# Score products packed into two full-depth products and one of 17 rows, in an attention layer on one core

**Trace summary.** The page is one execution under the profiler, slowest core; times in us unless marked ns, Lnnn a source line. Parts: engine busy times, 40 slices in busy tenths (PEclk is TensorE's granted clock), DMA queues, the critical chain, the costliest instruction groups (busy, mean ns, idle before and its releaser), DMA issues. The chain is left out here.

```text
span 4183.6 us, 54140 instructions
## 1 busy us (share of the span) xinstructions
PE 4031.9 (96%) x17552; PEld 2782.6 (67%) x17552; DVE 1918.8 (46%) x2504; ACT 1761.9 (42%) x1908; POOL 1878.7 (45%) x782
## 2 busy tenths in 40 slices
PE   6999999999978999999999999999999999998999
PEld 5889898888965555555555555555555555546887
DVE  5222213222116655555555555555555555643332
ACT  3212112121125555555555555555555555541111
POOL 1000000000005777777777777777777777770000
PEclk9999999999988999999999999999999999998999
DMA  5333423423245544444444444454455444425554
GB/s 199 133 117 122 147 102 136 143 100 140 100 129 130 124 122 121 121 121 121 121 121 121 121 121 124 124 126 124 124 124 123 123 123 121 115 59 184 198 191 155
DMA packets 446019, 540.51 MB, mean 129 GB/s; under 512 B 237871, under 2 KB 288047, under 8 KB 444813
## 3 DMA queue, kind: packets, MB, share of 16 engines
q1 hardware_dynamic: 445964, 539.79, 45.1%
HBM read 312.02 MB, written 227.26 MB: 129 GB/s over the span
## 5 line engine op out<-in xcount | busy, mean ns | idle before, releaser
L746 DVE TENSOR_REDUCE half_max<-aux 128x1 f32<-128x512 f32 x1504 | 1011.5, 688 | 924.2 <-PE aux L843 904.3
L634 POOL TENSOR_TENSOR prob_sum<-prob_sum,prob 128x1024 f32<-128x1024 f32 x576 | 1380.6, 2430 | 20.8 <-POOL q_lo L476 18.4
L696 ACT ACTIVATE prob<-ps_s 128x1024 f32<-128x1024 f32 x768 | 782.4, 1026 | 827.8 <-PE ps_s L867 793.9
L878 PE MATMUL ps_o<-prob,v 128*64 128x512 f32 x3072 | 743.6, 605 | 0.0
L843 PE MATMUL aux<-k_hi,q_hi 128*128 128x512 f32 x1504 | 579.1, 410 | 3.9 <-DVE half_max L746 3.9
L609 POOL MEMSET offs<- 128x128 f32 x1 | 0.2, 205 | 1197.7 <-POOLq L66 1197.7
L867 PE MATMUL ps_s<-q_hi,k_hi 128*128 128x512 f32 x1536 | 500.6, 407 | 17.7 <-ACT prob L696 17.7
L631 POOL TENSOR_TENSOR prob_sum<-prob 128x1024 f32<-128x1024 f32 x96 | 227.4, 2389 | 593.7 <-PE aux L893 563.7
L867 PE MATMUL ps_s<-q_max,k_lo 128*128 128x512 f32 x1536 | 481.4, 395 | 0.0
L867 PE MATMUL ps_s<-q_lo,k_hi 128*128 128x512 f32 x1536 | 478.3, 392 | 0.0
L346 PE MATMUL ps_qkv<-x_hi,w_hi 128*128 128x512 f32 x1152 | 450.1, 391 | 9.2 <-issue 9.2
(11 more groups left out here) (82 smaller groups left out, 4677.2 us busy)
## 6 DMA issues: line engine op xcount, KB each, us to landing
rel_d<-offs SPq DMA_DIRECT2D x96, 512.0 KB, 2.9
q_hi_d<-out_slots SPq DMA_DIRECT2D x96, 256.0 KB, 2.1
q_lo_d<-out_slots SPq DMA_DIRECT2D x96, 256.0 KB, 2.3
k_hi_d<-out_slots SPq DMA_DIRECT2D x96, 256.0 KB, 2.1
k_lo_d<-out_slots SPq DMA_DIRECT2D x96, 256.0 KB, 2.3
v_d<-out_slots SPq DMA_DIRECT2D x128, 192.0 KB, 2.1
qp<-q_hi_d SPq DMA_DIRECT2D x48, 512.0 KB, 6.3
qp<-q_lo_d SPq DMA_DIRECT2D x48, 512.0 KB, 7.9
```

Source lines behind the costliest of these rows:

```text
L634: nc.gpsimd.tensor_tensor(prob_sum[:, e, :], prob_sum[:, e, :], prob[:, e, kb % SLOTS, :], ALU.add).then_inc(sums[e], 1)
L696: nc.scalar.activation(prob[:, e, kb % SLOTS, :], ps_s[:, e, :], ACT.Exp).then_inc(exp_done, 1)
L746: nc.vector.reduce_max(half_max[:, t:t + 1], aux[:, (t % 2) * HALF:(t % 2 + 1) * HALF], AX_X).then_inc(max_done, 1)
L878: mm = nc.tensor.matmul(ps_o[own[e], cols], v[s][:, kb, own[e]], prob[:, e, kb % SLOTS, cols], start=(kb == 0), stop=(kb == KB - 1))
```

**Timings so far.**

| what | value |
|---|---|
| measured, median of 3 | 4185.65 us |
| the profiled execution: its own time, its span | 4185.69 us, 4183.6 us |
| TensorE matmul busy | 4031.9 us, 96% of the span |
| TensorE weight load busy | 2782.6 us, 67% |
| VectorE busy | 1918.8 us, 46% |
| ScalarE busy | 1761.9 us, 42% |
| GpSimd busy | 1878.7 us, 45% |
| in 1250 to 3700 us (attention): TensorE, VectorE, ScalarE, GpSimd busy | 2384.22, 1446.89, 1409.92, 1812.04 of 2450 us |
| in the same stretch: DMA engines' mean busy share, rate | 0.49, 122 GB/s |
| granted TensorE clock in the same stretch | 0.99 of full speed |

**Computes.**

```python
q5 = q.reshape(Bb, NH, H, W, HD)
rel_h_attn = jnp.einsum('bnhwc,hkc->bnhwk', q5, rel_h)      # rel_h[h, k] = rel_pos_h[h - k + 31]
rel_w_attn = jnp.einsum('bnhwc,wkc->bnhwk', q5, rel_w)
bias = rel_h_attn[..., :, None] + rel_w_attn[..., None, :]
scores = jnp.einsum('bnqd,bnkd->bnqk', q, k) * scale + bias.reshape(Bb, NH, L, L)
attn = jax.nn.softmax(scores, axis=-1)
out = jnp.einsum('bnqk,bnkd->bnqd', attn, v)
out = out @ proj_w.T + proj_b                               # x + out is returned
```

**Modification.** Per key step and head, three products of 128 rows become two. `k_split` holds k's high part twice (rows 0 to 63 and 64 to 127) against `q_split` with q's high and low parts; `k_mixed` holds k's low part and one-hot rows for w twice, against `q_mixed` with q's high part and the high and low parts of the w offsets. The h offsets and the maxima move into a third product (`local_scores`) of 17 rows: 8 rows of h offsets high, 8 low, one for the maximum, laid out at partitions 0, 32, 64 and 96 for the two heads and two halves of the queries, four matmuls that write four different PSUM banks. It opens each step, and comes at the end of the step before. The maximum tiles get operands of their own (`q_max`, `k_max`), loaded apart. The h offsets are split into high and low when they are copied from PSUM, and both parts are stored; the w offsets are split after the load. The loads are grouped anew: `load_local` is 16 transfers a pair, `load_max_rows` is 16 in place of 2. GpSimd no longer splits offsets, the copy of the output from PSUM goes from ScalarE to VectorE, the denominators take four matmuls of 32 columns each, the maximum tiles move to steps 2 to 6, and the weights of the output projection are loaded and split in the last pair.

```diff
...
-        q_hi = two("q_hi", [P, 2, T], F32R)
-        q_lo = two("q_lo", [P, 2, T], F32R)
-        q_max = two("q_max", [P, 2, T], F32R)
-        k_hi = two("k_hi", [P, 2, T], F32R)
-        k_lo = two("k_lo", [P, 2, T], F32R)
+        q_split = two("q_split", [P, 2, T], F32R)
+        q_mixed = two("q_mixed", [P, 2, T], F32R)
+        k_split = two("k_split", [P, 2, T], F32R)
+        k_mixed = two("k_mixed", [P, 2, T], F32R)
...
+        q_local = two("q_local", [P, NVAR, HALF], F32R)
+        k_local = sb("k_local", [P, 2 * P], F32R)
...
-        TILE_AT = ((), (), (4, 5, 6, 7)) + 3 * ((0, 2, 3, 5, 6, 7),) + ((0, 2, 4, 6, 7), (0, 2, 4, 5, 6))
+        TILE_AT = ((), (), (2, 3, 4, 4)) + 4 * ((0, 0, 1, 2, 3, 4, 4),) + ((),)
...
+            def load_scores(n, s):
+                both = lambda src: src[n].rearrange("(e p) t -> p e t", e=2)
+                sp.dma_start(words(q_split[s][own[0], :, :]), both(q_hi_d)).then_inc(scores_in, 16)
+                sp.dma_start(words(k_split[s][own[0], :, :]), both(k_hi_d)).then_inc(scores_in, 16)
+                sp.dma_start(words(q_split[s][own[1], :, :]), both(q_lo_d)).then_inc(scores_in, 16)
+                sp.dma_start(words(k_split[s][own[1], :, :]), both(k_hi_d)).then_inc(scores_in, 16)
+                sp.dma_start(words(q_mixed[s][own[0], :, :]), both(q_hi_d)).then_inc(scores_in, 16)
+                sp.dma_start(words(k_mixed[s][own[0], :, :]), both(k_lo_d)).then_inc(scores_in, 16)
+            def load_w_high(n, s):
+                sp.wait_ge(w_hi_done, 2 * (n + 1))
+                sp.dma_start(words(q_mixed[s][w_rows, :, :]), words(q_max[s][w_rows, :, :])).then_inc(w_in, 16)
...
             def store_offs(n, s):
                 for e in range(2):
                     sp.wait_ge(offs_out, 8 * n + 4 * (e + 1))
-                    sp.dma_start(rel_scratch[s, e], offs[:, e, :]).then_inc(offs_stored, 16)
-            def load_rel(n, s):
-                sp.wait_ge(offs_stored, 32 * (n + 1))
-                for a, rows in enumerate((h_rows, w_rows)):
-                    for e in range(2):
-                        src = bass.AP(rel_scratch.tensor, ((2 * s + e) * P + a * D) * T, [[T, HS], [T + WS, HS], [1, WS]])
-                        sp.dma_start(rel[rows[e], :].rearrange("p (a b) -> p a b", b=WS), src).then_inc(rel_in, 16)
+                    h_pairs = rel_scratch[s, e, 0:P].rearrange("(i low) t -> low i t", low=2)
+                    sp.dma_start(h_pairs[0], offs[own[0], e, :]).then_inc(offs_stored, 16)
+                    sp.dma_start(rel_scratch[s, e, P:], offs[own[1], e, :]).then_inc(offs_stored, 16)
+                    sp.wait_ge(h_lo_out, 4 * n + 2 * (e + 1))
+                    sp.dma_start(h_pairs[1], offs_low[own[0], e, :]).then_inc(offs_stored, 16)
+            def shifted(s, e, first, dims, more=0):
+                return bass.AP(rel_scratch.tensor, ((2 * s + e) * (P + D) + first) * T + more, dims)
+            def load_max_operands(n, s):
+                sp.dma_start(words(q_max[s][own[0], :, :]), q_hi_d[n].rearrange("(e p) t -> p e t", e=2)).then_inc(max_in, 16)
+                sp.dma_start(words(k_max[s][own[0], :, :]), k_hi_d[n].rearrange("(e p) t -> p e t", e=2)).then_inc(max_in, 16)
+            def load_h_high(n, s):
+                sp.wait_ge(offs_stored, 96 * (n + 1))
+                for e in range(2):
+                    src = shifted(s, e, 0, [[2 * T, HS], [2 * T + WS, HS], [1, WS]])
+                    sp.dma_start(words(by_row(q_max[s][top_rows, e, :])), src).then_inc(max_in, 16)
+            def load_w(n, s):
+                for e in range(2):
+                    src = shifted(s, e, P, [[T, WS], [T + HS, WS], [1, HS]])
+                    sp.dma_start(w_raw[:, e, :].rearrange("p (a b) -> p a b", b=HS), src).then_inc(w_in, 16)
+            def load_local(n, s):
+                for g in range(4):
+                    e, half = g // 2, g % 2
+                    rows = slice(32 * g, 32 * g + LOCAL - 1)
+                    for var in range(NVAR):
+                        src = shifted(s, e, 2 * 8 * var, [[T, LOCAL - 1], [2 * T + WS, HS // 2], [1, WS]], half * HS // 2 * (2 * T + WS))
+                        sp.dma_start(words(by_row(q_local[s][rows, var, :])), src).then_inc(local_in, 16)
             def load_max_rows(n, s):
                 sp.wait_ge(max_t_done, n + 1)
-                for e in range(2):
-                    dst = words(q_max[s][max_row[e], e, :]).rearrange("p (a b) -> p a b", b=P)
-                    sp.dma_start(dst, words(mx_t[e * KB:(e + 1) * KB, :])).then_inc(max_rows_in, 16)
+                for g in range(4):
+                    row = 32 * g + LOCAL - 1
+                    for var in range(NVAR):
+                        dst = words(q_local[s][row:row + 1, var, :]).rearrange("p (a b) -> p a b", b=P)
+                        sp.dma_start(dst, words(mx_t[4 * g:4 * g + 4, :])).then_inc(max_rows_in, 16)
...
             def pair(n, s):
                 if before(n, NIT - 1):
                     if positive(SCORES * n):
                         sp.wait_ge(s_done, SCORES * n)
-                    load_high(n + 1, 1 - s)
-                if before(n, NIT - 2):
-                    store_offs(n + 2, s)
-                if before(n, NIT - 1):
-                    load_low(n + 1, 1 - s)
+                    load_scores(n + 1, 1 - s)
+                    load_w_high(n + 1, 1 - s)
+                    load_local(n + 1, 1 - s)
                     if positive(KB * n):
                         sp.wait_ge(pv_done, KB * n)
                     load_v(n + 1, 1 - s)
+                if before(n, NIT - 2):
+                    sp.wait_ge(tile_done, TILES * (n + 1))
+                    load_max_operands(n + 2, s)
+                    store_offs(n + 2, s)
+                if before(n, NIT - 3):
+                    load_qp(n + 3)
+                if before(n, NIT - 2):
+                    load_h_high(n + 2, s)
+                    sp.wait_ge(w_lo_done, 2 * (n + 2))
+                    load_w(n + 2, s)
                 if positive(n):
                     reshape_denominators(n - 1)
                 if positive(n - 1):
                     store_o(n - 2)
...
                 for kb in range(1, KB):
-                    if kb in (3, 4) and before(n, NIT - 1):
-                        for e in range(2):
-                            pool.wait_ge(sums[e], (KB - 1) * n + kb - 1)
-                        low_rows(n + 1, 1 - s, kb - 3)
                     for e in range(2):
                         pool.wait_ge(exp_done, SCORES * n + 2 * kb + e + 1)
                         if kb == 1:
...
+            def copy_offs(n, c):
+                e, half = c // 2, c % 2
+                act.wait_ge(offs_done, 4 * n + c + 1)
+                if half == 0 and positive(n):
+                    act.wait_ge(offs_stored, 96 * n)
+                cols = slice(half * HALF, (half + 1) * HALF)
+                nc.scalar.activation(offs[own[0], e, cols].bitcast(F32R), aux[own[0], cols], ACT.Identity).then_inc(offs_out, 1)
+                nc.scalar.activation(by_column(offs[own[1], e, :])[:, half * HS // 2:(half + 1) * HS // 2, :],
+                                     by_row(aux[own[1], cols]), ACT.Identity).then_inc(offs_out, 1)
+            def w_high(n, s):
+                act.wait_ge(w_in, 16 * (3 * n + 2))
+                if positive(n - 1):
+                    act.wait_ge(tile_done, TILES * (n - 1))
                 for e in range(2):
-                    nc.scalar.activation(q_max[s][own[e], e, :], words(q_hi[s][own[e], e, :]), ACT.Identity).then_inc(q_copied, 1)
...
+                more = before(n, NIT - 2)
                 for kb in range(KB):
-                    for e in range(2):
-                        if kb == 0 and before(n, NIT - 2):
-                            copy_offs(n + 2, (e,))
-                        exp(n, kb, e)
-                    if kb == 0 and positive(n):
-                        copy_output(n - 1)
-                    if kb == 0 and before(n, NIT - 2):
-                        copy_offs(n + 2, (2, 3))
+                    exp(n, kb, 0)
+                    if kb == 1 and more:
+                        copy_offs(n + 2, 2)
+                    exp(n, kb, 1)
+                    if kb == 0 and more:
+                        copy_offs(n + 2, 0)
+                        copy_offs(n + 2, 1)
+                    if kb == 1 and more:
+                        copy_offs(n + 2, 3)
                     if kb == 1 and positive(n):
                         copy_denominators(n - 1)
...
+                    if kb == 1 and isinstance(n, int) and n == 0:
+                        w_high(1, 1)
+                    if kb == 5 and more:
+                        w_high(n + 2, s)
...
+            def h_low(n, c):
+                e, half = c // 2, c % 2
+                cols = slice(half * HALF, (half + 1) * HALF)
+                dve.wait_ge(offs_out, 8 * n + 2 * c + 1)
+                if half == 0 and positive(n):
```

(181 more changed lines are left out.)

248 lines of the change are left out of this document (103 added, 145 removed).

**After the run.** The edit cost 21.8% of the run time.

The changed kernel took 5098.63 us (median of 4, 5094.52 to 5104.85) against 4185.94 us before: 1.2181 times as long, with a 95% interval of 1.2165 to 1.2198.

The account below looks back on a forecast made before the run. TensorE bound at 51.4 us a pair would fall to about 49, then SyncE's issues bound: with waits for maxima 58 us a pair, 6.5 us more over 46 pairs, about 300 us; forecast 4450 us, range 4200 to 4750.

Parts of the forecast that it names:

- The 16 loads of the maxima: Before the next pair's first score product: 11 us of issue on SyncE, TensorE waits 8 to 10 us in every pair.
- TensorE's own work: TensorE's matmuls per pair: fall by some 4 us from 51.4 us; about 49 us with waits at the tiles.
- its own terms, 3.4 and 0.9 us off and 2.5 us on: TensorE per pair: fewer score matmuls, narrower denominators (half of 1.9 us back), waits for VectorE of 0.5 us in five steps.
- The group of four 17-row products: TensorE's new score matmuls: 0.5 us for each of eight groups if the four overlap, 4 us in all.
- The crowded tiles: Seven maximum tiles per step: VectorE needs 4.8 us against 3.5 us of matmuls; TensorE waits perhaps 0.5 us in five steps.
- SyncE as the next bound: SyncE's issues become the bound: 16 local loads add 10 to 15 us, total near 50 us a pair.
- the w offsets that block ScalarE: Loads of w offsets may come too late for ScalarE's split in step 5, blocking the exponentials; no size given.

**Why the prediction was wrong.**

I forecast a slower kernel, 4450 us with 4200 to 4750, and it took 5098.63 us. The direction and most terms of the sum were right; one whole wait of TensorE, which cost about half of the loss, was missing.

In pairs: I took 58 us for a pair of heads, and a pair took 70.9 us. Of the 12.9 us between them the missing wait (VectorE and TensorE held up by the late denominators) is 10.1 us, the lower clock behind it 1.7 us, and the lower clock behind the other wait 2.4 us, while that other wait was 1.2 us shorter than the 9 us that I had taken. The stated 4450 us is also not quite the recorded sum, which with 300 us on top of 4186 us gives about 4485 us; the miss is far larger than that.

**The main cause.** The changed kernel is slower because TensorE stands still twice in every pair of heads, and SyncE's one order of transfers stands behind each wait. Undoing the effect of both by two small edits, with every byte of the new traffic kept, took it from 5098.63 to 4288.57 us, 89% of the 913 us that it had lost. The first wait alone accounts for 438 us (4660.38 us with the reciprocal of the denominators moved from step 4 to step 6 in VectorE's order), the second for 382 us (4716.48 us with the maxima loaded by 4 transfers in place of 16). The rival, that the new traffic itself costs the time (705.50 MB in place of 540.51 MB), is out as the main cause: all of it was still there when these 810 us came back.

**The step that failed: nothing was said of the denominators.** The prediction followed SyncE's order to the loads of the maxima and of the w offsets, and never to `reshape_denominators`, the store and load that turn the denominators for the reciprocal. The change moves it from right behind the load of v to behind the stores and shifted loads of the offsets of the pair after next. The denominators were ready at 2172.15 us and their store was issued at 2196.69 us, 24.5 us later. VectorE, whose order was left as it was, takes their reciprocal between the tiles of steps 4 and 5, and stood for 12.07 us there; TensorE, two tiles ahead of it, for 10.24 us. In the kernel before, the trace of ten pairs shows no wait of VectorE at this reciprocal; the load stands 12 us ahead of it (SyncE's issues, then VectorE):

```profile
2128.33 0.56 SPq L536 DMA_DIRECT2D den_d<-den  x1
2133.59 0.32 SPq L538 DMA_DIRECT2D den_cols<-den_d  x1
```

```profile
2145.94 0.25 DVE L762 RECIPROCAL rec_cols<-den_cols 128x16 f32<-128x16 f32 x1
```

Moving the reciprocal to behind the tiles of step 6 removed 9.8 us a pair (70.9 to 61.1 us between the transposes of the maxima). That proves the wait, and not yet that the new place of the store caused it: no run puts the store back. The trace speaks for it. The load of v was issued by 2178.66 us, from the issue of the store to the reciprocal it took 4.4 us, and VectorE came to the reciprocal at 2189.05 us, so in its old place, by this estimate, the denominators would have come about 6 us early. The DMA engines were busier at that time, which the estimate leaves out.

**The 16 loads of the maxima: right, and nearly their size.** The prediction said 11 us of issue, and 8 to 10 us of waiting in each pair. The trace has 9.94 us and 7.79 us, a little less of each. The next score product of this kernel can't start before these loads land, and they can't be issued before the maxima of step 7 are transposed. With 4 transfers of the same bytes the issue took 2.36 us and the wait 0.30 us. The Trainium skill, "DMA: Bandwidth & Descriptors", section "Rules for kernel authors", advises to coalesce many small transfers. The trace agrees, with 0.62 us of issue for each of 16 and 0.59 us for each of 4.

**The clock: not in the sum.** After each wait the granted clock is 0.50, the level of 1.2 GHz. From the first 17-row product of a pair to its first product with v it took 5.8 us on average behind the wait of 7.8 us (30 pairs, 4.9 to 6.2 us), and the same run of matmuls one step later, at 2.4 GHz, takes 3.4 us. Behind the other wait 4.8 us stand against 3.1 us. That is 2.4 and 1.7 us a pair, about 190 us in 46 pairs. The Trainium skill, "TensorE: Matmul & The Clock Gate", section "HAM oscillation — how this bites in real kernels", describes a kernel that waits for a transfer in every turn of its loop and starts each turn cold. The trace agrees, with two such waits a pair.

**TensorE's own work: right.** The prediction put a pair without the long waits at about 49 us (its own terms, 3.4 and 0.9 us off and 2.5 us on, give 49.6 us). From the mean pair of 70.9 us the waits (10.1 and 7.8 us) and the clock (4.1 us) leave 48.9 us. The group of four 17-row products takes 0.44 us (2208.41 to 2208.85 us), where the prediction estimated 0.5 us; one after the other, at 0.23 us for each as for a full matmul, they would take 0.93 us (an estimate). The Trainium skill, "TensorEngine Tiling (Array Packing)", section "Theoretical Speedup", gives up to 4 times for a dimension of at most 32; the trace shows about 2.1 times here.

**The crowded tiles: right in kind, somewhat too small.** Seven maximum tiles now stand in one step, and VectorE needs 0.69 us for each. The prediction took 0.5 us of waiting in five steps, 2.5 us a pair; the change has four such steps, and a fifth with four tiles. A step with seven tiles takes 6.70 us. A step of the kernel before with six tiles took 6.22 us (from one product with v at 2103.39 us to the next at 2109.61 us). One tile more (0.23 us), four full score matmuls fewer (0.93 us) and the group of 17-row products (0.44 us) would make it 5.96 us, so TensorE loses 0.74 us in each, 3.0 us a pair, besides what the fifth step loses. So the step got longer, though it holds four full score matmuls fewer. A good part of the packing's gain goes here.

**SyncE as the next bound, and the w offsets that block ScalarE: present, but small.** In the changed kernel ScalarE never waits for the w offsets, since the long waits give their load time. It does with both edits in place: 5.2 us each time, of which TensorE feels 2.7 us. Letting ScalarE split them after step 7 in place of step 5 took off only 27 us (4288.57 to 4261.45 us), since TensorE then waits 2.6 us a pair at the maxima instead. Loading only a quarter of the h offsets of the 17-row products took off 28 us, issuing these loads as 4 transfers in place of 16 took off 16 us. None of the three reached the 4080 to 4130 us that I had expected of it.

**What stays open.** The best kernel measured that leaves nothing out (both edits, and the later split) takes 4261.45 us, still 1.8% more than the one before. A pair takes 53.0 us there, against 51.6 us before the change. Its trace names what could go: 2.6 us a pair of waiting at the maxima, 1.3 us of lower clock behind that (on average; in 11 of 42 pairs the matmuls kept the higher level's pace), and some 3 us at the tiles, which are part of the 48.9 us above. Without them a pair would take about 46 us, by this estimate; no run shows it. The wait at the maxima has two parts: their loads are issued 1.8 us after the maxima are ready, behind the reciprocals' transfers, and TensorE goes on 2.0 us behind the end of their issue, against 1.2 us with the 4 loads alone. Why they land later was not tried; 1 MB of loads and stores had been issued right before them. Whether better places for the tiles and for the denominators would make the packing pay was not tried either.

**What to carry to other kernels.**

When a change moves transfers within one engine's in-order queue, list every transfer whose place changes, also the small ones that the change isn't about, and for each one the instruction that waits for it on an in-order engine, with its place: a store and a load of 8 KB each cost about half of the loss here. A load whose data is made at the end of one turn and needed at the start of the next pays the issue of each of its transfers in full; make it few transfers, or use it late. A shorter program for the bounding engine is worth only what the next engine's pace leaves of it, so compare step lengths and not sums: here 6.70 us against 6.22 us, with less work in the longer step.

**What the runs showed of the hardware that was not expected.**

The time that SyncE needs to issue a transfer isn't told by its size and count of short rows. In the lines of the changed kernel above, two loads of 1024 rows of 128 bytes each took 0.92 us to issue (L541), and right behind them two more of as many rows and bytes took 3.62 us (L546). The load of v took 0.36 us to issue with both edits, 1.67 us behind the four large loads of local offsets, and 2.81 us in one pair of the run with a quarter of the local loads. The busy share of the DMA engines doesn't explain it: it was 94.7%, 95.0% and 77.1%. The cause stays open.

Waits shorter than the two long ones were enough for the lower clock, though not each time. In the run with a quarter of the local loads TensorE stood still for 2.65 us in front of the maxima's product. It went on at the higher level, and two pairs of score matmuls that started 2.1 and 3.0 us after the restart took 1.05 us each, where they take 0.62 us at the higher level; the granted clock from 2146 to 2149 us was 0.50. With the split after step 7, TensorE waited 1.9 to 3.9 us there in each of 42 pairs, and in 31 of them the next run of matmuls was slow (4.8 to 6.2 us in place of 3.4 us). A wait of 2.74 us is among these, and one of 2.73 us among the 11 others.
